# A two-layer graph network on one core: the last stage moved into the second layer's walk, the votes into the normalisation, the turning one body later

## The chip, the core and the metric
One core of a Trainium2 chip runs the whole program as one launch. The metric is the device time of one execution in microseconds (us), the median over several.

## The reference
12500 nodes with 128 features, 400000 edges sorted by their destination `dst`. Twice a layer is added to x:
```
h = relu(layernorm(x));  x = x + segment_sum(w_e * h[src], dst) @ W.T + b
h = relu(layernorm(x));  x = x + L1(h)
L1:  s, v  = h[:, :32] @ Wus, h[:, 32:] @ Wuv (three components)      up-table, one row a node
     per edge: weights = MLP(edge_attr_8): 8 -> 64 -> silu -> 64 -> silu -> 128
               message (256) = products of s[src], v[src], edge_attr_4 and the weights
     out = segment_sum(message, dst) / 10 @ [Wos, Wov]                 256 -> 128
```
The second layer's sum has 256 values a node, so its last linear map needs a finished node, that is, all edges of that node.

## The kernel before
**Names.** A tile is 128 edges. G = 5 tiles are an item, BODY = 5 items a body, CH = 5 bodies a macro, M = 25 macros the walk of one layer (625 items, 125 bodies). A block is 128 nodes; there are 98. SBUF holds `arena` (98 blocks of x; in the second layer the edge tables are laid over it) and `agg` (two planes of the sums, 12544 columns each). An item covers at most W = 64 nodes, whose first is in `base_i`.

**Setup.** SP loads x in four parts, then the first edge data and 42 small weights. ACT's queue issues `dst` (d1), its 4-byte bounds (`raw_bounds`, two transfers of 625 elements) and `w_t`. DVE (`row_stats`, `row_scales`) and ACT (`norm`, L431) normalise fourteen groups of seven blocks; SP stores them as h0_table (L301) and sets `table_ready`. Then DVE votes (L647 to L659): is dst sorted, does each item fit in W nodes, do items follow closely. PE sums the votes; with all of them passed `passes` is 1, otherwise 196. All engines read it.

**Layer 1 (n = 0).** GpSimd gathers, tile by tile, 128 rows of the table by the indices in `picks` (L403), 25 buffers in `rows`, one body deep. A gather waits for `table_ready`, for its item's `picks` (ACT) and for the buffers' last use (`L.used`). PE multiplies the rows by `hot`, the matrix that DVE makes of destinations and weights (L735), DVE adds the 64 columns to `agg` (L720, `add_sums`). After items 0, 2 and 4 of a body a `step` closes one block: ACT copies sums, PE maps them, DVE adds x and takes statistics, ACT normalises, PE maps to the up-table, SP stores x1 (L312) and up (L317). Two steps and a last table row follow the walk.

**Layer 2 (n = 1).** `self.used` is here the semaphore `mixed`. PE makes the two hidden layers (L931, L937) for coming items, ACT applies silu (L486, L495), PE the edge weights (L948); ACT and DVE scale rows (L412, L787), DVE reduces and multiplies (`mix`: L809, L812), PE scatters (L1021), DVE adds 2 x 64 columns (L725). Weights and messages go by halves of two and three tiles. The order on each engine is written out by hand and held by counting semaphores.

**Turning.** Once a macro the edge data of the next are turned to one column a tile: SP loads them (L274, L279), DVE makes floats (L712), PE transposes in one round (layer 1) or six (layer 2) (L912 to L924), ACT copies out. This lies in the macro's first body.

**Last stage.** After the walk, in 14 groups of seven blocks: SP loads x1, ACT copies the sums (L412), PE maps (L1067), DVE adds x1 (L884), SP stores.

The loops that order the queues of GpSimd, and the end of SP's:
```
after(pool, pool_turn, L.picks_ready, BODY * (p * (NBODY + 1) + n) + j + 1)
after(pool, pool_turn, L.used, p * (NIT + 1) + seq + 2 if L.n == 0 else 2 * p * NIT + 2 * seq + 2)
```
Of the kernel before, what the change touches and what calls it, by code (L numbers as in the profile page):

```python
# [7 lines left out]
G = 5  # L8
# [17 lines left out]
def build_gnn(nc, x, src, dst, ea4, ea8, ew, W0, b, Wus, Wuv, A1, b1, A2, b2, A3, Wos, Wov, out):  # L26
# [4 lines left out]

    f32, i32, bf16 = mybir.dt.float32, mybir.dt.int32, mybir.dt.bfloat16
# [23 lines left out]
    STEPS = (0, 2, 4)  # L56
    NST = len(STEPS)
# [6 lines left out]
    with ExitStack() as ctx:  # L64
# [50 lines left out]
        falls = scratch[:, 0:1563].bitcast(bf16)[:, 0:C1 - 1]  # L115
# [20 lines left out]
        fin = arena[:, 0:4 * GW]  # L136
        fin_sums = rows[:, :, :].rearrange("p s d -> p (s d)")[:, 0:2 * GW]

        agg_planes = agg[:, :].rearrange("p (k n) -> p k n", k=2)
        HALVES = [(0, min(GW, 512)), (min(GW, 512), GW)]  # L140
        HALVES = [h for h in HALVES if h[1] > h[0]]
        NH = len(HALVES)
        blocks_in = lambda h: range(HALVES[h][0] // P, HALVES[h][1] // P)
        where = lambda g: (g * P // 512, g * P % 512)

# [8 lines left out]
        b_lin, b_turned, b_up = (bank[i][:, 0:P] for i in range(3))  # L154

# [3 lines left out]
        order_in = sem("order_in")  # L159
        w_t_in = sem("w_t_in")  # L160
# [21 lines left out]
        fin_out = sem("fin_out"); fin_stored = sem("fin_stored"); fin_saved = sem("fin_saved")  # L182
# [71 lines left out]
        def _(sp):  # L254
            rows_of = lambda table, t: table[ds(t * GW, GW), :].rearrange("(b p) d -> p b d", p=P)
            cut = lambda ap: ap.rearrange("p (b d) -> p b d", d=P)
            sp.wait_ge(x_zeroed, 1)
            for i, (a, z) in enumerate(X_PARTS):
                to = min(z * GB, NB - 1)
                sp.dma_start(cut(arena[:, a * GW:to * P]),  # L260
                             x[a * GW:to * P, :].rearrange("(b p) d -> p b d", p=P)).then_inc(x_in[i], 16)
            sp.dma_start(arena[0:TAIL, (NB - 1) * P:NB * P], x[(NB - 1) * P:N, :]).then_inc(x_in[-1], 16)
# [6 lines left out]
            def load_edges(L, prep, macro, ends=True, feats=True):  # L269

                after(sp, sp_turn, L.turned, L.rounds * prep + 1)
                if ends:
                    for to, of in edge_data[L.n]:
                        sp.dma_start(to, tiles(of)[ds(MT * macro, MT), :]).then_inc(L.meta_in, 16)  # L274
                if feats and L.n == 1:
                    items = ea8.rearrange("(i t b e) c -> i t b (e c)", b=16, e=8, t=G)
                    for q in range(PAIRS):
                        for k in range(2):
                            sp.dma_start(raw_ef[q:q + PAIRS * (IM - 1) + 1:PAIRS, :, k, :],  # L279
                                         items[ds(IM * macro, IM), min(2 * q + k, G - 1), :, :]).then_inc(L.ef_in, 16)  # L280

            def load_all_edges(L):

                with sp.Fori(0, passes) as p:
                    with sp.Fori(1, M) as macro:
                        load_edges(L, L.preps_before(p) + macro, macro)
                    load_edges(L, L.preps_before(p) + M, 0)
                    load_edges(L, L.preps_before(p) + PREPS, 0)
                after(sp, sp_turn, L.meta_in, 16 * 3 * (L.preps_before(passes) + 1))
                if L.n == 1:  # L290
                    after(sp, sp_turn, L.ef_in, 16 * 2 * PAIRS * (L.preps_before(passes) + 1))
# [27 lines left out]
            def store_body(p, m, c):  # L319
                n = m * CH + c  # L320
                for q, j in enumerate(STEPS):
                    t = (p * NBODY + n) * NST + q
                    item = n * BODY + j
                    block_at = lambda i: sp.value_load(block_i[0:1, ds(i, 1)], min_val=0, max_val=NODES - 2 * P)
                    store_x1(t, block_at(item + 1))
                    store_up(t, block_at(item if q == 0 else item - 1))

            with sp.Fori(0, passes) as p:
                load_edges(L, L.preps_before(p) + 1, 1)
                after(sp, sp_turn, L.blocks, p + 1)  # L330
                with sp.Fori(0, M - 2) as m:
                    store_body(p, m, 0)
                    load_edges(L, L.preps_before(p) + m + 2, m + 2)
                    with sp.Fori(1, CH) as c:
                        store_body(p, m, c)
                for m in (M - 2, M - 1):
                    store_body(p, m, 0)
                    load_edges(L, L.preps_before(p) + m + 2, 0)
                    with sp.Fori(1, CH) as c:
                        store_body(p, m, c)  # L340
            after(sp, sp_turn, L.meta_in, 16 * 3 * (L.preps_before(passes) + 1))

            done = passes * NBODY * NST
            sp.sem_inc(layers[1].turned, 1)
            load_edges(layers[1], 0, 0, feats=False)
            store_x1(done, LAST * P)
            store_up(done, sp.value_load(block_i[0:1, NIT:NIT + 1], min_val=0, max_val=NODES - 2 * P))
            store_x1(done + 1, (LAST + 1) * P)
            store_up(done + 1, LAST * P)
            store_up(done + 2, (LAST + 1) * P)  # L350
            after(sp, sp_turn, x1_stored, 16 * (done + 2))
            after(sp, sp_turn, up_stored, 16 * (done + 3))
            sp.sem_inc(table_ready, 1)
            load_edges(layers[1], 0, 0, ends=False)
            load_all_edges(layers[1])

            sp.wait_ge(layers[1].walked, 1)
            fin_x1 = lambda t: fin[:, ds((t % 2) * GW, GW)]
            fin_st = lambda t: fin[:, ds(2 * GW + (t % 2) * GW, GW)]

            sp.dma_start(cut(fin_x1(0)), rows_of(x1_table, 0)).then_inc(fin_x, 16)
            with sp.Fori(0, NBG - 1) as t:

                after(sp, sp_turn, fin_x, 16 * t + 16)
                after(sp, sp_turn, fin_out, NH * t + NH)
                sp.dma_start(cut(fin_x1(t + 1)), rows_of(x1_table, t + 1)).then_inc(fin_x, 16)
                sp.wait_ge(fin_out, NH * t + 2 * NH)
                sp.dma_start(rows_of(out, t), cut(fin_st(t))).then_inc(fin_stored, 16)
                after(sp, fin_saved, fin_stored, 16 * t + 16)
            sp.wait_ge(fin_out, NH * NBG + NH)  # L370
            st = fin[:, 2 * GW + (NBG - 1) % 2 * GW:][:, 0:GW]
            last = (NBG - 1) * GW
            sp.dma_start(out[last:last + GW - P, :].rearrange("(b p) d -> p b d", p=P),
                         cut(st[:, 0:GW - P])).then_inc(fin_stored, 16)
            sp.dma_start(out[last + GW - P:N, :], st[0:TAIL, GW - P:GW]).then_inc(fin_stored, 16)
            sp.wait_ge(fin_stored, 16 * (NBG - 1 + 2))
# [3 lines left out]
        def _(pool):  # L380
            nc.gpsimd.memset(ones[:, :], 1.0).then_inc(consts, 1)
# [5 lines left out]
            nc.gpsimd.memset(agg_all[:, 0:P + NODES], 0.0).then_inc(agg_zeroed, 1)  # L387
            pool.wait_ge(passes_ready, 1)
            passes = pool.value_load(small_i[0:1, 0:1], min_val=1, max_val=PASSES)

            for L in layers:
                pool.sem_inc(L.used, (G, 2 * G)[L.n])
                with pool.Fori(0, passes) as p:
                    after(pool, pool_turn, table_ready, L.n + 1)
                    with pool.Fori(0, NBODY) as n:
                        for j in range(BODY):
                            seq = n * BODY + j
                            after(pool, pool_turn, L.picks_ready, BODY * (p * (NBODY + 1) + n) + j + 1)
# [11 lines left out]
        def _(act):  # L410
            def copy(to, of, **k):
# [3 lines left out]
            act.dma_start(small_i[0:P - 1, 1:2], dst.rearrange("(r c) -> r c", r=P)[1:P, 0:1],  # L415
                          allow_slow_non_contiguous=True).then_inc(order_in, 16)
            bounds = dst.rearrange("(a i e) -> a i e", a=1, e=G * P)
            act.dma_start(raw_bounds[:, 0, :], bounds[:, :, 0], allow_slow_non_contiguous=True).then_inc(order_in, 16)
            act.dma_start(raw_bounds[:, 1, :], bounds[:, :, G * P - 1],
                          allow_slow_non_contiguous=True).then_inc(order_in, 16)  # L420
            act.dma_start(w_t[:, :], W0).then_inc(w_t_in, 16)

# [81 lines left out]

            def step(t, at):
# [10 lines left out]
            for L in layers:  # L516
                act.sem_inc(L.turned_out, 1)
                if L.n == 1:
                    act.sem_inc(L.mlp_out, 1)
                with act.Fori(0, passes) as p:  # L520
                    done = p * MLP_PASS
                    if L.n == 0:
                        after(act, act_turn, L.hot_ready, p * (NIT + 1) + 1)
                        after(act, act_turn, L.blocks, p + 1)
# [4 lines left out]
                    for j in range(BODY):  # L529
                        copy_picks(L, j, 0)  # L530
                    if L.n == 1:
# [3 lines left out]
                        for r in range(4):  # L535
                            silu_hidden1(L, r, 0, done + r)
                        silu_hidden2(L, 0, done + 4)

                    def walk_body(m, c):
# [28 lines left out]
                    with act.Fori(0, M) as m:  # L568
                        walk_body(m, 0)
                        tables_stand(L, p, m + 1)  # L570
                        with act.Fori(1, CH) as c:
                            walk_body(m, c)
# [522 lines left out]
```

## Time and profile before
| what | us |
|---|---|
| median of 3 runs (lowest, highest) | 8049.11 (8049.03, 8053.5) |
| the profiled execution's own time | 8050.12 |
| its span, first to last instruction | 8048.3 |
| GpSimd busy / PE busy / DVE busy / ACT busy | 5912.6 / 5938.9 / 4189.9 / 3337.8 |
| mean granted TensorE clock | 0.981 |

The shares of busy time are means over four different stages: setup, two walks of 3125 gathers each, last stage. The slices of the page show PE at 0.6 in the first walk and 0.8 in the second, GpSimd at 0.7 in both. Idle time has to be read stage by stage. In the rows L-numbers are lines of this kernel; the two numbers at the head of a timeline row are its start and length in us. A stretch gives the busy us of PE, PEld (weight loads), DVE, ACT and POOL (GpSimd) in this order, then the granted clock, the busy share of the DMA engines and GB/s.

### The profile page before, as it was taken

How to read it: one execution, taken by the hardware profiler on the slowest of the kernel's cores; microseconds unless marked ns; L12 is line 12 of the kernel's file. 1: busy time of each engine (PE TensorE's matmuls, PEld its weight loads, DVE VectorE, ACT ScalarE, POOL GpSimd, SP SyncE). 2: the span in 40 equal slices, each digit the busy share in tenths (PEclk: the TensorE clock that was granted, in tenths of full speed). 3: DMA queues.
4: the chain of work that ended last, by engine and by line, in shares of the span. 5: the costliest groups of instructions: out<-in, count | busy, mean ns of one | idle time of the engine just before them, and what ended most of it. 6: DMA issues, size and time to landing. Idle time of an engine off the chain costs nothing.

```text
span 8048.3 us, 162972 instructions
## 1 busy us (share of the span) xinstructions
PE 5938.9 (74%) x30223; PEld 4973.2 (62%) x30223; DVE 4189.9 (52%) x14666; ACT 3337.8 (41%) x10632; POOL 5912.6 (73%) x6258
## 2 busy tenths in 40 slices
PE   3666666666666666666688888888888888888887
PEld 2555555555555555555567777777777777777776
DVE  5333333333333333333356666666666666666664
ACT  2111111111111111111166766766676676677665
POOL 4777777777777777777667777777777777777773
PEclk9999999999999999999999999999999999999999
DMA  4222222222222222222222222222222222222223
GB/s 108 66 66 68 66 66 67 66 66 66 67 66 66 67 66 66 66 67 66 64 59 63 58 58 58 63 58 58 63 58 58 58 63 58 58 63 58 58 58 96
DMA packets 442047, 520.40 MB, mean 65 GB/s; under 512 B 182637, under 2 KB 335745, under 8 KB 441776
## 3 DMA queue, kind: packets, MB, share of 16 engines
q0 software_dynamic: 200000, 410.00, 19.7%
q1 hardware_dynamic: 240228, 107.51, 4.8%
q10 hardware_dynamic: 1676, 1.67, 0.1%
q14 instruction: 137, 1.12, 0.0%
q8 instruction: 6, 0.10, 0.0%
HBM read 456.42 MB, written 62.30 MB: 64 GB/s over the span
## 4 chain that ended last, share of the span: by engine, by line
POOL 42%; issue 29%; PE 15%; ACT 5%; DMA 3%; POOLq 2%; ACTq 2%; DVE 1%; DVEq 0%; SPq 0%; PEldq 0%
POOL rows L403 42%; PE bank L1021 4%; ACT arena L412 3%; PE bank L937 3%; PE bank L948 2%; PE bank L931 2%; DMA rows<-up_table,picks 2%; ACT arena L486 1%; POOLq L228 1%; PE bank L912 1%; PE bank L924 1%; ACTq L412 1%; PE bank L1004 1%; DMA out_dram<-arena 1%; ACT agg L431 0%
## 5 line engine op out<-in xcount | busy, mean ns | idle before, releaser
L403 POOL DMA_INDIRECT rows<-h_table,picks x3125 | 2952.3, 945 | 1040.4 <-issue 946.6
L403 POOL DMA_INDIRECT rows<-up_table,picks x3125 | 2948.9, 944 | 998.9 <-issue 918.9
L1004 PE MATMUL bank<-hot,rows 128*128 128x64 f32 x6250 | 1462.6, 421 | 871.6 <-DMA rows<-h_table,picks 856.3
L1004 PEld LDWEIGHTS bank<-hot,rows 128*128 128x128 f32 x6250 | 1385.8, 330 | 971.4 <-issue 916.5
L1021 PEld LDWEIGHTS bank<-hot,scratch 128*128 128x128 f32 x12500 | 1624.2, 198 | 303.3 <-DVE scratch L812 170.8
L412 ACT ACTIVATE arena<-rows,arena 128x128 f32<-128x128 f32 x6250 | 1784.8, 362 | 54.2 <-issue 18.9
L1021 PE MATMUL bank<-hot,scratch 128*128 128x64 f32 x12500 | 1607.0, 277 | 104.4 <-DVE scratch L812 104.2
L948 PE MATMUL bank<-a_pair,scratch 128*128 128x256 f32 (+1 forms) x3756 | 985.0, 372 | 0.0
L798 DVE TENSOR_REDUCE arena<-arena 128x64 f32<-128x192 f32 x1250 | 533.7, 427 | 857.5 <-ACT arena L412 839.3
L749 DVE TENSOR_TENSOR scratch<-bank,arena 128x128 f32<-128x128 f32 x377 | 109.8, 291 | 1636.9 <-PE bank L961 1636.9
L412 ACT ACTIVATE picks<-src_t 128x5 int32 (+1 forms) x1260 | 256.8, 204 | 1697.8 <-DMA rows<-h_table,picks 1135.1
L735 DVE TENSOR_SCALAR hot<-iota_free,dst_t,w_edge 128x64 f32<-128x64 f32 x3130 | 791.4, 340 | 115.4 <-issue 74.8
L787 DVE TENSOR_TENSOR arena<-rows,bank 128x128 f32<-128x128 f32 x2500 | 682.2, 314 | 311.1 <-DMA rows<-up_table,picks 306.8
L809 DVE TENSOR_TENSOR scratch<-arena,bank 128x384 f32<-128x384 f32 x1250 | 804.8, 644 | 0.3 <-PE bank L948 0.3
L931 PE MATMUL bank<-arena,a_blocks 128*128 (+1 forms) x2016 | 555.1, 399 | 217.1 <-ACT scratch L495 211.3
L966 PE MATMUL bank<-w_up,scratch 128*128 128x128 f32 x756 | 289.6, 487 | 535.0 <-DVE scratch L742 535.0
L937 PE MATMUL bank<-arena,a_pair 128*128 (+1 forms) x1254 | 566.9, 535 | 130.3 <-ACT arena L486 108.1
L948 PEld LDWEIGHTS bank<-a_pair,scratch 128*128 128x128 f32 x3756 | 639.6, 198 | 36.1 <-issue 0.6
L510 ACT ACTIVATE deviations<-spread 128x1 f32<-128x1 f32 x377 | 76.4, 203 | 1345.5 <-DVE spread L757 1345.5
L486 ACT ACTIVATE arena<-bank,b_col 128x480 f32 (+1 forms) x504 | 557.0, 1105 | 180.1 <-PE bank L931 176.9
L966 PEld LDWEIGHTS bank<-w_up,scratch 128*128 128x128 f32 x756 | 189.3, 311 | 635.0 <-issue 634.4
L931 PEld LDWEIGHTS bank<-arena,a_blocks 128*128 128x128 f32 x2016 | 361.8, 200 | 292.8 <-issue 133.9
(112 smaller groups left out, 4721.6 us busy)
## 6 DMA issues: line engine op xcount, KB each, us to landing
rows<-h_table,picks POOLq DMA_INDIRECT x3125
rows<-up_table,picks POOLq DMA_INDIRECT x3125
up_table<-scratch SPq DMA_DIRECT2D x378, 64.0 KB
x_table<-scratch SPq DMA_DIRECT2D x377, 64.0 KB
arena<-in_edge_attr_dram SPq DMA_DIRECT2D x162, 100.0 KB
arena<-in_edge_attr_dram SPq DMA_DIRECT2D x27, 250.0 KB
h_table<-agg SPq DMA_DIRECT2D x14, 448.0 KB, 6.2
arena<-x_table SPq DMA_DIRECT2D x14, 448.0 KB, 3.9
```

Of the source, the lines that this page charges most:

```text
L403: pool.indirect_dma_start(out=rows[:, s, :], out_offset=None, in_=L.table[:, :], in_offset=bass.IndirectOffsetOnAxis(ap=picks[:, s:s + 1], ...
L412: return nc.scalar.activation(to, of, ACT.Copy, **k)
L486: nc.scalar.activation(hid1[:, ds((n % 2) * BODY * PAIRS, BODY * PAIRS), :].rearrange("p q (b e) -> p e b q", e=NE8) [:, 2 * r:2 * r + 2], ...
L735: last = v.tensor_scalar(hot[:, THIRD[j], t, :], iota_free[:, :], dst_t[:, ds(col + t, 1)], w_edge[:, ds(col + t, 1)], ALU.is_equal, ALU.mult)
L787: last = v.tensor_tensor(scaled[g][:, :, :, 5 + i, :].rearrange("p c k u -> p k c u"), rows[:, G * j + a:G * j + z, :].rearrange("p k (c u ...
L798: v.tensor_reduce(scaled[g][:, 0, :, 4, :], scaled[g][:, 1, :, 5:8, :].rearrange("p k i u -> p k u i"), axis=AX.X, op=ALU.add).then_inc(L. ...
L809: v.tensor_tensor(msg[g][:, :, 1:4, :], four[:, :, 1:4, :], wts[:, 0].unsqueeze(2).to_broadcast([P, 2 * (z - a), 3, MUL]), ALU.mult)
L931: last = mm(b_mlp[:, 16 * BODY * PAIRS * i:16 * BODY * PAIRS * (i + 1)], a1_blocks[:, 2 * r + i, :], ef_t[:, :, ds((n % (2 * CH)) * BODY * ...
L937: mm(b_mlp[:, 0:PAIRS * P].rearrange("p (q e) -> p q e", q=PAIRS), a2_pair[:, :], hid1[:, ds((n % 2) * BODY * PAIRS + PAIRS * j, PAIRS), : ...
L948: last = mm(to[:, :, 64 * (2 * q - a):64 * (2 * q - a + k)], hid2[:, THIRD[j], q, :], a3_pair[:, :].rearrange("p (h x) -> p h x", h=2)[:, ...
L1004: last = mm(b_sums[j][:, 0:W], rows[:, G * j + t, :], hot[:, third, t, :], start=t == 0, stop=t == G - 1)
L1021: last = mm(b_sums[j][:, W * half:W * (half + 1)], msg[g][:, 2 * k + half, :, :].rearrange("p c u -> p (c u)"), hot[:, third, a + k, :], s ...
```

## The change
Four parts:
1. **Setup.** The three bound transfers and `w_t` move from ACT's queue to GpSimd's. GpSimd subtracts neighbours of d1 (`falls`, int32, in the second plane of `agg`) after its own clearing. DVE votes on the bounds before the first tile, on the order after tile 3 and judges after tile 5. Two votes are stricter: three successive item starts within 128 nodes, the last item in the last block. DVE clears the plane after `make_blocks`, and `w_out` is made there.
2. **Change of layer.** One closing step instead of two; SP issues feature loads between the last stores; the second layer's first picks are those that the first layer's last body copied.
3. **Last stage.** Items 0 and 3 of each body of layer 2 carry a step: ACT stages 256 columns of sums (`stage_last`, behind the first half's scaling), PE maps them behind the first scatter and edge weights (`last_linear`), DVE adds x1 at the item's end (`add_x1`), SP stores the block and loads the next x1. `make_blocks` also runs in layer 2, and DVE's `add_sums` waits for the staging. Two blocks are left after the walk.
4. **Turning** goes to each macro's second body, DVE's floats behind the first.

```diff
-    STEPS = (0, 2, 4)
+    STEPS = ((0, 2, 4), (0, 3))
@@ sync
+                    else:
+                        store_out(t, block_at(item))
+                        load_x1(block_at(item + (steps + (BODY,))[q + 1] - j))
+                    if prep is not None and q == 0:
+                        load_edges(L, prep, macro)
+                        if L.n == 1:
+                            load_feats(L, macro, 0, 2)
+                    elif prep is not None and L.n == 1:
+                        load_feats(L, macro, 2, 2 * PAIRS)
...
+            load_edges(layers[1], 0, 0)
+            load_feats(layers[1], 0, 0, 3)
+            store_up(done, LAST * P)
+            store_x1(done, (LAST + 1) * P)
+            load_feats(layers[1], 0, 3, 4)
+            store_up(done + 1, (LAST + 1) * P)
+            load_feats(layers[1], 0, 4, 6)
+            after(sp, sp_turn, x1_stored, 16 * (done + 1))
+            after(sp, sp_turn, up_stored, 16 * (done + 2))
+            sp.sem_inc(table_ready, 1)
@@ gpsimd
+            pool.dma_start(small_i[0:P - 1, 1:2], dst.rearrange("(r c) -> r c", r=P)[1:P, 0:1],
+                           allow_slow_non_contiguous=True).then_inc(bounds_in, 16)
+            bounds = dst.rearrange("(a i e) -> a i e", a=1, e=G * P)
+            pool.dma_start(raw_bounds[:, 0, :], bounds[:, :, 0], allow_slow_non_contiguous=True).then_inc(bounds_in, 16)
+            pool.dma_start(raw_bounds[:, 1, :], bounds[:, :, G * P - 1],
+                           allow_slow_non_contiguous=True).then_inc(bounds_in, 16)
+            pool.dma_start(w_t[:, :], W0).then_inc(w_t_in, 16)
...
+            pool.wait_ge(order_in, 16)
+            nc.gpsimd.tensor_tensor(falls, d1[:, 0:C1 - 1], d1[:, 1:C1], ALU.subtract).then_inc(fallen, 1)
@@ scalar, layer 2, between the two halves' scaling
+                                if j in STEPS[1]:
+                                    seq = n * BODY + j
+                                    t = (p * NBODY + n) * NSTS[1] + STEPS[1].index(j)
+                                    after(act, act_turn, L.added, p * (NIT + 1) + seq + 1)
+                                    at = act.value_load(block_i[0:1, ds(seq, 1)], min_val=0, max_val=NODES - 2 * P)
+                                    stage_last(t, at)
@@ vector
+            vote_bounds()
             for i, (a, z) in enumerate(X_PARTS):
...
+                    if t == 3:
+                        vote_order()
+                    if t == 5:
+                        judge()
...
+            def add_x1(t, sums, x1, to, loads, stores):
+
+                after(dve, dve_turn, fin_x, 16 * (loads + 1))
+                after(dve, dve_turn, fin_stored, 16 * stores)
+                dve.wait_ge(fin_ready, t + 1)
+                v.scalar_tensor_tensor(out=to, in0=sums, scalar=INV_OUT, in1=x1, op0=ALU.mult, op1=ALU.add
+                                       ).then_inc(fin_out, 1)
@@ tensor, layer 2
+                            if j == BODY - 1:
+                                after(pe, pe_turn, fin_out, (p * NBODY + n + 1) * NSTS[1])
                             scatter(0)
                             edge_weights(L, p, seq + 1, (j + 1) % BODY, 0)
+                            if j in STEPS[1]:
+                                if j == 0:
+                                    after(pe, pe_turn, L.added, p * (NIT + 1) + seq + 2)
+                                last_linear((p * NBODY + n) * NSTS[1] + STEPS[1].index(j))
                             hidden2(L, n + (j + 2) // BODY, (j + 2) % BODY, now + min(2 * j + 1, 8))
...
                     with pe.Fori(0, M) as m:
                         walk_body(m, 0)
+                        walk_body(m, 1, turns=True)
```

## Rows read from the trace of the kernel before
**Rows 1.** The span in stretches: length, busy us by engine, clock, DMA
```profile
55.90:80.20 24.30, 0.87 (x3) 0.61 (x3) 14.73 (x36) 9.82 (x28) 0.00 (x0) 1.00 0.94 265
...
4035.00:7952.60 3917.60, 3432.14 (x20665) 2878.90 (x20664) 2590.11 (x7537) 2704.98 (x8251) 2948.88 (x3125) 0.96 0.23 59
...
7961.60:8048.30 86.70, 53.72 (x393) 51.04 (x392) 17.22 (x33) 26.48 (x28) 0.00 (x0) 0.90 0.51 148
```

**Rows 2.** Groups of instructions, GpSimd: busy us, mean ns, idle before
```profile
L403 POOL DMA_INDIRECT rows<-up_table,picks x3125 | 2948.9, 944 | 998.9 <-issue 918.9 <-DVE scratch L812 42.8 <-ACT picks L412 37.2
```

**Rows 3.** Who waited for whom: us in total, times, longest
```profile
PE bank L931 <- ACT scratch L495: 211.3, 276, 1.8
...
POOL rows L403 <- DVE scratch L812: 42.8, 86, 6.7
```

**Rows 4.** Timeline of the setup
```profile
13.58 11.10 ACTq L421 DMA_DIRECT2D w_t<-in_L_gnn_W_dram  x1
...
55.92 19.67 SPq L301 DMA_DIRECT2D h_table<-agg  x14
...
60.69 3.41 DVE L647 TENSOR_TENSOR scratch<-rows 128x3124 bf16<-128x3124 int32 x1
...
67.58 0.16 DVE L649 TENSOR_TENSOR small<-rows,small_i 127x1 f32<-127x1 int32 x1
...
71.44 0.14 DVE L659 TENSOR_SCALAR small<-small 1x1 f32<-1x1 f32 x1
...
82.81 10.51 DVE L837 MEMSET agg<- 128x12544 f32 x1 [6.39 <-issue]
93.24 0.42 DVE L679 TENSOR_SCALAR base_i<-base_f,flag 1x651 int32<-1x651 f32 x1
...
100.45 1.14 POOL L403 DMA_INDIRECT rows<-h_table,picks  x1 [88.27 <-ACT picks L412]
```

**Rows 5.** The normalising ACT line, and SP's table stores
```profile
L431 ACT ACTIVATE agg<-arena,scales x98: 477/478/492, 26.8 to 65.2; 128x128 f32<-128x128 f32 x98
...
DMA to landing us min/median/max: 3.1/6.2/6.3
```

**Rows 6.** Timeline of the change of layer
```profile
4019.31 0.37 SPq L317 DMA_DIRECT2D up_table<-scratch  x1
...
4024.34 3.06 SPq L317 DMA_DIRECT2D up_table<-scratch  x2
...
4028.82 6.92 SPq L279 DMA_DIRECT2D arena<-in_edge_attr_dram  x6
...
4035.07 0.94 POOL L403 DMA_INDIRECT rows<-up_table,picks  x1 [30.24 <-ACT picks L412]
...
4071.89 0.94 POOL L403 DMA_INDIRECT rows<-up_table,picks  x1 [5.91 <-DVE scratch L812]
```

**Rows 7.** Timeline of DVE, second macro of layer 2: items' messages
```profile
4220.87 0.35 DVE L812 TENSOR_TENSOR scratch<-arena,bank 128x192 f32<-128x192 f32 x1
...
4261.06 0.35 DVE L812 TENSOR_TENSOR scratch<-arena,bank 128x192 f32<-128x192 f32 x1
...
4266.61 0.35 DVE L812 TENSOR_TENSOR scratch<-arena,bank 128x192 f32<-128x192 f32 x1
...
4291.56 0.35 DVE L812 TENSOR_TENSOR scratch<-arena,bank 128x192 f32<-128x192 f32 x1
```

**Rows 8.** Timeline: two ACT copies, and the last stage's map on PE
```profile
3995.12 0.31 ACT L412 ACTIVATE scratch<-agg 128x128 f32 x1 [0.82 <-issue]
...
4041.34 0.42 ACT L412 ACTIVATE arena<-bank 128x300 f32<-128x300 f32 x1 [4.95 <-PE bank L912]
...
7977.67 3.39 PE L1067 MATMUL bank<-w_out,rows 128*128 128x128 f32 x28 [3.33 <-DVE arena L884]
```

**Rows 9.** Timeline: the last add of layer 2, the last store
```profile
7961.24 0.29 DVE L725 TENSOR_TENSOR agg<-bank,agg 128x128 f32 x1 [1.86 <-PE bank L1021]
...
8045.32 0.52 SPq L375 DMA_DIRECT2D out_dram<-arena  x1
```

More of the change, by code:

```diff
@@ L267, in _, with load_feats, load_edges @@
                          [(raw_ends[:, 0, :], src), (raw_ends[:, 1, :], dst), (raw_ea[0:MT], ea4)]]
-            def load_edges(L, prep, macro, ends=True, feats=True):
-                after(sp, sp_turn, L.turned, L.rounds * prep + 1)
[L272 to L291, printed above, removed]
+            def load_feats(L, macro, a, z):
+                items = ea8.rearrange("(i t b e) c -> i t b (e c)", b=16, e=8, t=G)
+                for i in range(a, z):
+                    q, k = i // 2, i % 2
+                    sp.dma_start(raw_ef[q:q + PAIRS * (IM - 1) + 1:PAIRS, :, k, :],
+                                 items[ds(IM * macro, IM), min(2 * q + k, G - 1), :, :]).then_inc(L.ef_in, 16)
+            def load_edges(L, prep, macro):
+                after(sp, sp_turn, L.turned, L.rounds * prep + 1)
+                for to, of in edge_data[L.n]:
+                    sp.dma_start(to, tiles(of)[ds(MT * macro, MT), :]).then_inc(L.meta_in, 16)
             sp.sem_inc(layers[0].turned, 1)
@@ L323, in store_body @@
+            def store_body(L, p, n, macro=None, prep=None):
+                steps = STEPS[L.n]
+                for q, j in enumerate(steps):
+                    t = (p * NBODY + n) * NSTS[L.n] + q
                     item = n * BODY + j
                     block_at = lambda i: sp.value_load(block_i[0:1, ds(i, 1)], min_val=0, max_val=NODES - 2 * P)
[L325 to L340, printed above, removed]
@@ L371, in _ @@
[L371 to L376, printed above, removed]
+                    if L.n == 0:
+                        store_x1(t, block_at(item + 1))
+                        store_up(t, block_at(item if q == 0 else item - 1))
+                    else:
+                        store_out(t, block_at(item))
+                        load_x1(block_at(item + (steps + (BODY,))[q + 1] - j))
@@ new lines, in _ @@
+            walk(layers[0])
+            done = passes * NBODY * NSTS[0]
+            sp.sem_inc(layers[1].turned, 1)
+            load_edges(layers[1], 0, 0)
[7 more added lines that the diff above has]
+            after(sp, sp_turn, up_stored, 16 * (done + 2))
@@ new lines, in _ @@
+            sp.sem_inc(table_ready, 1)
+            walk(layers[1])
+            done = passes * NBODY * NSTS[1]
+            sp.dma_start(last_x, x1_table[(LAST + 1) * P:NODES, :]).then_inc(fin_x, 16)
+            after(sp, sp_turn, fin_out, done + 1)
+            sp.dma_start(out[LAST * P:(LAST + 1) * P, :], fo).then_inc(fin_stored, 16)
+            after(sp, sp_turn, fin_out, done + 2)
+            sp.dma_start(out[(LAST + 1) * P:N, :], last_st[0:TAIL, :]).then_inc(fin_stored, 16)
+            after(sp, sp_turn, fin_stored, 16 * (done + 2))
@@ L966, in table_rows, with last_linear @@
                 mm(b_up, h_turn, w_up[:, :], start=True, stop=True).then_inc(up_done, 1)
+            def last_linear(t, to=b_fin, sums=fin_sums, staged=1):
+                after(pe, pe_turn, fin_staged, t + staged)
+                after(pe, pe_turn, fin_out, t)
+                for k in range(2):
+                    last = mm(to, sums[:, P * k:P * (k + 1)], w_out[:, k, :], start=k == 0, stop=k == 1)
+                last.then_inc(fin_ready, 1)
             pe.wait_ge(w_in, 16 * len(loads))
```

309 lines of the change are left out of this document (153 added, 156 removed).

## The prediction
> **What bounds the kernel now.** I read the page for shares, then the span in stretches, the gathers' group, who made GpSimd wait, and the timeline of the three places where GpSimd does not gather. The last gather ends at 7952.6, so the two edge walks are the whole kernel but for four pieces. The stretches [rows 1] show PE busy for 3432 of 3918 us in the second layer while GpSimd is at 2949, which looks like a TensorE bound. The gathers say otherwise [rows 2]: 3125 in each layer (the first layer's group is alike), 0.944 us each, and nearly all idle before them is "issue", 0.3 us a gather. GpSimd thus emits one gather every 1.25 us, one item (five gathers) every 6.24 us and one body (25) every 31.2 us, whatever the others do. Of its waits in the second layer for DVE's mixed messages, 42.8 us in 86 times [rows 3], 0.3 each is that ordinary gap, so 17 us are real. Outside both walks lie the setup (first gather at 100.45), the change of layer, the drain (7952.6 to 7961.5), and the last stage (86.7 us).
>
> **Setup.** The chain in [rows 4]: ACT is held until 24.7 by its own DMA issues, and its normalising runs from 26.8 to 65.7 [rows 5]; DVE ends its part at 60.7, when L647 starts, and votes until 71.6; the table stores start at 55.9, behind the small loads on SP's queue, and are issued by 75.6. The last, begun some 1.5 us before that, lands after 6.2 us [rows 5], at 80.2. DVE then clears a plane (10.5 us by its row, but L679 behind it starts 13 after the landing), makes the plan, and the first gather goes out 7.2 us after L679. The change puts the clearing behind the plan and the picks, and judges before normalising ends. Worked out:
> - The 4-byte bounds go to GpSimd's queue. DVE's first work is now the vote on them. From L649 to the end of L659 is 4.0 us [rows 4]; a longer reduction and one more pass of 0.8 make 5.5. No row shows when the bounds land from that queue. Below: the gathers' pace, 128 descriptors in 0.944 us, emits their 1377 by 11 and lands them by 13. Above: 30, behind everything, a landing of 6 us after the 24.7 at which ACT's issues end now. I take 18, since those issues show descriptors that trickle beside x. DVE then normalises from 23.5, ACT from 26 as now.
> - Two pauses on DVE, 3.4 + 0.3 for the reduction of the falls and 1.6 for the judgement: ACT ends some 4.5 us later, near 70, DVE's scales at 66. GpSimd's issues (11 us), its clearing (10.7 us for 12672 columns, in the page's small groups) and the subtraction must be done when DVE has had four tiles, about 34. For 3124 columns the clearing's rate gives 2.6 us, DVE's comparison took 3.4 (L647); no row bounds it above, but anything up to 10 is in time. I take 7, twice DVE's. The Trainium skill (GPSIMD Engine Reference, 3.1) gives 2.6 cycles per element for two inputs at its 1.2 GHz: by that estimate 6.8 us, and the sum would be the same.
> - Stores still start at 55.9 and are bound by the transfers, DMA 94% busy [rows 1]; ready at 80.2. The picks (66 + 2.7 for reading the pass count + 7.3) stand at 76, hidden under them. GpSimd needs 1.1 from its wait to a gather: first gather at 81.4. **Gain 19.0.** The cover is 4 us: bounds that land after 24 cost one for one, down to a gain of 7 at 30.
> - The clearing (13 us) now lies beside the first item's gathers; DVE is free at 94, the first item is summed at 91, and the buffers hold 25 gathers. No cost. w_out's making (1 us) lies there too.
>
> **Layer 1** keeps its 3125 steps: nothing in it is near GpSimd's pace.
>
> **Change of layer** [rows 6]. One of the three closing steps goes, 5.0 us by the distance of two table stores (4019.3, 4024.3), so the last store is issued at 4022 instead of 4027.1. SP then issues two feature loads of 1.2 us before it waits: table ready at 4024.9 against 4028.8. The picks already stand from the first layer's last body, so the gather follows at 4025.7 and not at 4035.07. **Gain 9.3.** The blocks of the second layer (six DVE passes, 4 us) lie beside the turning. The 26th gather waits for the first item's messages and goes at 4071.89 now. They stand sooner by the step's 5.0, by 0.6 of picks and by 2.2 of waiting for features that now come early, later by 0.7 for the staging: 4064.8. Due at 4056.9 (31.2 after the first), it stalls 7.9 (now 5.6). The first body is then free of turning and wins back 5; the second has it, with 40 us and its two steps for five items against 31.2 [rows 7], from a reserve that is all but empty: some 7 more. Stalls of 15 for 17. **Gain 2.**
>
> **Last stage inside layer 2.** Removed: 86.7 us after the final add. Left of it: two stagings, two maps, two adds, two stores. From 7961.5: ACT 0.3 + 0.42 + 0.42, PE 0.6, DVE 0.3, SP's issue 0.5, and from the last issue (8045.3) to the end 3.0 as now [rows 9]: 5.7. **Gain 81.0.**
> Added, twice a body: ACT 0.82 for a read of a register and its waits plus 0.42 for 128x256 (0.31 for 128 columns, 0.42 for 300 [rows 8]); PE four matmul records, a seventh of 3.4 us; DVE one add of 0.29 [rows 9]; SP one store and one load of 64 KB, of which the next step has at least 12 us. Per body that is 2.5 ACT, 1.0 PE, 0.6 DVE. What it costs is read from the pace of the items where GpSimd does not set it [rows 7]: five items that catch up take 24.9 us (4266.6 to 4291.6), five of a turning body 40.2 (4220.9 to 4261.1). A macro of five then needs 4 x 24.9 + 40.2 = 139.8 of GpSimd's 156.1: 3.26 us a body are free. In catching up PE has no gap, ACT about 0.7 an item. ACT's addition fits nearly into its gap and into the 1.0 us by which the second hidden layer is early for PE; PE's 0.5 does not: 0.6 a step, 1.2 a body. The two ends: 0 (all in gaps) and 2.4 a step (nothing overlaps: 1.24 + 0.5 + 0.3 and hand-overs), 4.8 a body. I take 1.2, since the records of PE stand without a gap. DVE's sum of the item waits for the staging: that ends 0.9 before it is due. So hidden, **cost 0**. Turning in the second body leaves the edge data a body more to land, behind SP's stores: no cost.
>
> **The sum.** 19.0 + 9.3 + 2 + 81.0 = 111.3 from the profiled run's 8050.1, whose span is 8048.3; that run stands 1.0 over the median, which I take off: 7937.8.
>
> **Rivals.**
> 1. *Late votes.* The bounds land near 30 or the falls after 45, and all tiles wait: gain of setup 7 to 0 instead of 19. For: ACT's issue of these very loads took up to 24.7 us. Against: they are first on an idle queue. 7950 to 7957.
> 2. *The clearing holds GpSimd.* DVE's 13 us memset now runs beside the gathers; if each blocks the other the first items come 12 later: 7950. Against: the walks are full of DVE work beside gathers, and their mean is 0.944 in both layers [rows 2]. The Trainium skill (SBUF — State Buffer, "Who interferes with whom") says that a two-port DVE instruction shuts GpSimd out and stalls its descriptors, which speaks for this rival; whether a memset is one, no run here shows.
> 3. *The item chain becomes the bound: the slower side.* The staging on ACT, the map on PE and the add run one after another in each step. Over 3.26 us added to a body, each further us costs 125. Slower than before from (111 + 16) / 125 = 1.0 more, 4.3 a body; at the end 4.8 it is 1.54 x 125 = 193 less 111: 8131. For: PE is already at 88% and waits 211 us for ACT's second hidden layer [rows 3], which the staging is put ahead of. Against: 4.8 needs no overlap at all. A middle case, 3.5 to 4 a body, gives 7970 to 8030.
> 4. *It falls into 196 passes.* The votes got stricter: three item starts within 128 nodes and a last one at 12416 or more. Worked out from the drawn dst, the widest is 124 and the last starts at 12459: excluded.
>
> **How the numbers follow.** Forecast 0.66; rival 1 0.14; rival 2 0.05; rival 3 0.15, of which 0.05 ends slower and 0.01 near the old time. The low end has bounds that land early and no second stall, and stores up to 2 us sooner: 7927. The high end takes in rivals 1 and 2 and the mildest of 3: 7966; left out are about 0.15. What this kernel's measurement tells from no change is about 0.2%, 16 us: faster 0.94, same 0.01, slower 0.05.
>
> **What would show it.** First gather of layer 1 at 81 (later, and ACT's first Relu past 28: rival 1; a gather row of several us: rival 2). First gather of layer 2 about 21 us after the last of layer 1, a first stall near 8. From the second macro on no wait of GpSimd above its gap; waits for DVE's mixed message there make rival 3. The end 5 to 7 us after the last add of layer 2. The forecast is wrong if the walk of the second layer is longer than 3920 us or the setup keeps its 100.

## The result, and the profile after

The changed kernel takes 7982.9 us (median of 4, 7982.8 to 7984.1) against 8051.2 for the kernel before beside it: a ratio of 0.9915, with a 95% interval of 0.9898 to 0.9933. It is 68 us faster. Forecast were 7937.8 us, 7927 to 7966 at the outside: the direction was right, and 45 us of the gain did not come. The profiled execution takes 7984.1 us (span 7982.3), 66.0 less than that of before. (Single executions of three of these kernels, the one before, h3 and k1, lie 15 to 21 us above their others; those of h3 and k1 are the profiled ones, and in them every gather takes some 3 ns more.)

Cut at GpSimd's gathers, the two spans differ like this (us; "change of layer" is from the start of the last gather of layer 1 to that of the first of layer 2):

| | before | after | gain | forecast |
|---|---|---|---|---|
| start to first gather | 100.45 | 79.09 | 21.4 | 19.0 |
| layer 1, first to last gather | 3903.4 | 3927.1 | -23.7 | 0 |
| change of layer | 31.2 | 24.3 | 6.9 | 9.3 |
| layer 2, first to last gather | 3916.6 | 3937.2 | -20.7 | 2 |
| last gather to the end | 96.7 | 14.6 | 82.1 | 81.0 |
| sum | | | 66.0 | 111.3 |

The three rows outside the walks are within 3 us of their terms. The two walks are not, and they lose alike. The costliest groups of the changed kernel say what happened (busy us, mean ns of one, idle before):

```profile
L416 POOL DMA_INDIRECT rows<-h_table,picks x3125 | 2975.8, 952 | 1010.4 <-issue 1009.4
L416 POOL DMA_INDIRECT rows<-up_table,picks x3125 | 2972.6, 951 | 988.9 <-issue 922.0
```

Before, the means were 945 (first layer) and 944 [rows 2]; now they are 952 and 951, in the layer without the last stage as in the layer with it. The gap behind each gather is still 0.305 us. To a tenth, the means went from 944.7 to 952.3 and from 943.6 to 951.2 ns: 7.6 ns on 6250 gathers are 47 us. Nothing waits longer; the bound itself has become slower. A total of idle and busy time hides that easily: it is seen only in the mean of one.

The stretches of the two walks and of the end say the same (length; busy us of PE, PE's weight loads, DVE, ACT and GpSimd, with counts; clock; DMA share; GB/s):

```profile
79.10:4006.20 3927.10, 2425.55 (x9058) 2023.98 (x9058) 1515.58 (x6775) 551.23 (x2195) 2974.87 (x3125) 1.00 0.25 66
4030.50:7968.70 3938.20, 3554.54 (x21665) 3072.73 (x21665) 2607.24 (x7785) 2778.35 (x8505) 2972.59 (x3125) 0.94 0.26 67
7977.80:7982.30 4.50, 1.27 (x10) 0.97 (x8) 0.58 (x2) 0.72 (x2) 0.00 (x0) 1.00 0.10 26
```

PE is busy for 122 us more than in [rows 1] (1000 records of the map, at a granted clock of 0.94 instead of 0.96) and hinders nobody: of GpSimd's waits from 4200 us on (total, times, longest), none is above its ordinary gap, so the last stage inside the layer costs the walk nothing.

```profile
POOL rows L416 <- issue: 863.9, 2834, 0.3
POOL rows L416 <- DVE scratch L859: 40.2, 132, 0.3
```

The setup of the changed kernel, in its timeline (start us, us, engine, line, what, releaser):

```profile
1.34 0.72 POOL L385 DMA_DIRECT2D small_i<-in_dst_dram  x1 [0.84 <-POOLq L1137]
2.06 0.71 POOL L388 DMA_DIRECT2D scratch<-in_dst_dram  x1
...
3.40 0.57 POOL L391 DMA_DIRECT2D w_t<-in_L_gnn_W_dram  x1
...
4.74 10.65 POOL L398 MEMSET agg<- 128x12672 f32 x1
13.07 0.16 DVE L656 TENSOR_TENSOR small<-rows,small_i 127x1 f32<-127x1 int32 x1 [9.28 <-DMA scratch<-in_dst_dram]
13.26 2.46 DVE L657 TENSOR_SCALAR base_f<-scratch 1x625 f32<-1x625 int32 x1
15.36 5.61 POOL L400 TENSOR_TENSOR agg<-rows 128x3124 int32<-128x3124 int32 x1
15.76 5.88 DVE L659 TENSOR_TENSOR scratch<-scratch,base_f 1x625 f32<-1x625 int32 x1
...
25.53 1.45 DVE L634 BATCH_NORM_STATS2 stats<-arena 128x6 f32<-128x128 f32 x7
...
53.89 20.16 SPq L292 DMA_DIRECT2D h_table<-agg  x13
...
68.18 5.47 ACT L436 ACTIVATE agg<-arena,scales 128x128 f32<-128x128 f32 x14
...
79.09 1.07 POOL L416 DMA_INDIRECT rows<-h_table,picks  x1 [58.12 <-issue]
```

GpSimd's four issues take 2.7 us, not 11, and the bounds stand at 13.07, the lower end of the forecast (18 was taken). What that won was lost at once: L657 takes 2.46 us where its like took 0.47 in the kernel before, and L659 5.88 where its like took 0.80. L657 ends 0.3 after GpSimd's clearing, L659 0.7 after GpSimd's subtraction. Run e2 below, which has the clearing but not the subtraction, shows that it is these two: its first pass still takes 3.02 and ends 0.3 after the clearing, its second takes 0.80 again.

```profile
4.72 10.65 POOL L398 MEMSET agg<- 128x12672 f32 x1
...
12.69 3.02 DVE L655 TENSOR_SCALAR base_f<-scratch 1x625 f32<-1x625 int32 x1
15.74 0.80 DVE L657 TENSOR_TENSOR scratch<-scratch,base_f 1x625 f32<-1x625 int32 x1
```

DVE normalises from 25.5, where the forecast had 23.5, and ACT ends at 73.7. Even so the table's stores start at 53.9 (before 55.9, [rows 4]) and the first gather goes at 79.09.

The change of layer:

```profile
4017.91 5.11 SPq L275 DMA_DIRECT2D arena<-in_edge_attr_dram  x3
...
4020.97 0.28 ACT L425 ACTIVATE scratch<-bank 128x128 f32<-128x128 f32 x1 [1.08 <-PE bank L1009]
...
4023.24 0.83 SPq L308 DMA_DIRECT2D up_table<-scratch  x1
...
4026.41 0.28 ACT L425 ACTIVATE scratch<-bank 128x128 f32<-128x128 f32 x1 [4.78 <-DMA up_table<-scratch]
...
4026.79 0.34 SPq L308 DMA_DIRECT2D up_table<-scratch  x1
...
4030.47 0.95 POOL L416 DMA_INDIRECT rows<-up_table,picks  x1 [23.31 <-issue]
...
4068.64 0.95 POOL L416 DMA_INDIRECT rows<-up_table,picks  x1 [7.08 <-DVE scratch L859]
```

The rows that the store of 4023.24 takes stood at 4021.25; three feature loads held SP's queue. ACT's next copy waits for that store to land, so the last store is as late: 4026.79, where the forecast's 4022, moved by the 2.3 us by which layer 1 ends later, would be 4024.3. The gather follows it by 3.7, as forecast. The first stall of layer 2 (7.08 against a gap of 0.30) is 6.8; forecast were 7.9.

And the end, from the last add of layer 2 (before: [rows 9]):

```profile
7977.48 0.29 DVE L764 TENSOR_TENSOR agg<-bank,agg 128x128 f32 x1 [1.85 <-PE bank L1074]
7978.11 0.42 ACT L425 ACTIVATE scratch<-agg 128x256 f32<-128x256 f32 x1 [2.00 <-DVEq L916]
...
7979.99 0.29 DVE L809 SCALAR_TENSOR_TENSOR zeros<-bank,w_t 128x128 f32<-128x128 f32 x1 [0.15 <-PE bank L1121]
7980.48 0.40 SPq L379 DMA_DIRECT2D out_dram<-zeros  x1
```

The add ends at 7977.8 and the span 4.5 later; forecast were 5.7.

### The profile page after: what moved, and what is told of

It reads as the page before. It is cut to its first block, busy times and chain, and to the rows that moved or that the text cites. A ratio compares the mean times of both kernels' runs of the same rounds, so it can differ in the third digit from the quotient of the medians.

```text
span 7982.3 us, 172075 instructions
## 1 busy us (share of the span) xinstructions
PE 6005.4 (75%) x30832; PEld 5116.3 (64%) x30832; DVE 4196.2 (53%) x14890; ACT 3380.2 (42%) x10847; POOL 5968.2 (75%) x6263
## 4 chain that ended last, share of the span: by engine, by line
POOL 41%; issue 27%; PE 20%; ACT 4%; DMA 2%; POOLq 2%; ACTq 2%; DVE 1%; DVEq 0%; SPq 0%
POOL rows L416 41%; PE bank L1074 6%; PE bank L991 4%; PE bank L974 3%; PE bank L980 3%; ACT arena L425 3%; DMA rows<-up_table,picks 2%; POOLq L229 1%; PE bank L955 1%; PE bank L1016 1%; ACTq L425 1%; PE bank L967 1%; ACT scratch L500 1%; ACT arena L491 1%; DVE scratch L859 0%
## 5 line engine op out<-in xcount | busy, mean ns | idle before, releaser
L974 PE MATMUL bank<-arena,a_blocks 128*128 (+1 forms) x2016 | 571.1, 409 | 269.6 <-ACT scratch L500 263.8
```

Source lines behind the costliest of these rows:

```text
L974: last = mm(b_mlp[:, 16 * BODY * PAIRS * i:16 * BODY * PAIRS * (i + 1)], a1_blocks[:, 2 * r + i, :], ef_t[:, :, ds((n % (2 * CH)) * BODY * ...
```

## The experiments

What had to be found is why a gather takes 8 ns more in both layers. GpSimd's own instructions ahead of the gathers differ in two things: four direct loads (plain transfers, without indices), and one integer subtraction. All times are medians; beside each run stands a run of the kernel before (8050.2 to 8051.2).

**1. Undo one or both** (theory A: the loads; B: the subtraction; C: neither). For each run the edit, and what was expected:

```diff
e1  -pool.dma_start(...) x4                 +act.dma_start(...) x4
e2  -nc.gpsimd.tensor_tensor(falls, ...)    +v.tensor_tensor(falls, ...)
e3  both
e4  in the kernel before: -act.dma_start(...) x4   +pool.dma_start(...) x4
```

> The changed kernel with the three bound loads and W0's load back on ACT's queue; GpSimd keeps the subtraction of the falls and issues no transfer of its own but the gathers. Theory A (direct loads issued by GpSimd leave each later gather 8 ns longer): the mean gather falls from 952 to 944 ns, 50 us less over 6250 gathers, and since the votes come late again the first gather goes out some 5 to 15 us later than 79: 7938 to 7948 us. Theory B (the subtraction on GpSimd leaves it slower) or theory C (neither; loop, layout or table): the gathers stay at 952 and the kernel takes 7988 to 7998 us.

> The changed kernel with the subtraction of the falls on DVE; GpSimd keeps the four direct loads. Theory A: the gathers stay at 952 ns, time within 5 us of 7983 (DVE has one more pass of 3.4 us in its fourth tile, but is no longer stretched by GpSimd's pass). Theory B: the gathers fall to 944 and the kernel takes 7930 to 7938 us. Theory C: 952, as A.

> The changed kernel with both undone: loads on ACT's queue, subtraction on DVE. Theories A and B: 944 ns, 7938 to 7950 us. Theory C: 952 ns and 7988 us or more, and the cause is outside GpSimd's setup.

> The kernel before with nothing changed but the queue of the four small loads (GpSimd's instead of ACT's). Theory A: gathers at 952 ns, 50 us more in the walks, less 0 to 8 us in the setup since ACT is free at 5 instead of 24.7: 8092 to 8101 us. Theories B and C: gathers at 944 ns, 8043 to 8051 us.

Measured: e1 7944.8 us, e2 7947.1, e3 7950.3, e4 8057.9. The gathers of e1, e2 and e4:

```profile
L409 POOL DMA_INDIRECT rows<-h_table,picks x3125 | 2953.2, 945 | 1022.3 <-issue 951.8
```
```profile
L414 POOL DMA_INDIRECT rows<-h_table,picks x3125 | 2959.2, 947 | 1015.2 <-issue 1015.2
```
```profile
L411 POOL DMA_INDIRECT rows<-h_table,picks x3125 | 2958.5, 947 | 1034.7 <-issue 943.9
```

C falls: it is GpSimd's setup. But so do A and B by themselves: e2 and e4 lie outside both of the ranges given for each. Taking away either one brings the gathers back; the loads alone leave 2 ns (e2, e4), the subtraction alone nothing (e1), both together 7 to 8. The first gather goes at 87.7 in e1 and 90.6 in e3, since the bounds land later from ACT's queue: the move of the loads is worth 8.6 us of setup and, with the subtraction behind them, costs 49 in the walks.

**2. Kind, place, length or order.** D: the number or place of GpSimd's instructions sets it. E: it is the pair, a direct load and a two-input pass.

```diff
f2  -nc.gpsimd.tensor_tensor(falls, ...)   +nc.gpsimd.memset(<one column>)   falls on DVE
f3  +nc.gpsimd.memset(<one column>)        ahead of the subtraction
f4  -pool.dma_start(<the three bounds>)    +act.dma_start(...)   only W0's load stays
h3  as f2, with nc.gpsimd.tensor_tensor(<one column>) for the memset
h4  as f4, W0's load behind the subtraction instead of ahead of it
```

> The changed kernel with its four direct loads on GpSimd, the subtraction of the falls on DVE, and in its place in GpSimd's stream a memset of one column with the same two semaphores. The number and order of GpSimd's instructions is that of the changed kernel. Theory D (it is the place or the number of GpSimd's instructions, whatever they do, that sets the pace of the gathers behind them): 952 ns a gather, 7983 to 7990 us. Theory E (it is the two-input integer operation together with direct loads): 945 to 947 ns as in the run with the subtraction on DVE, 7944 to 7950 us.

> The changed kernel with one more instruction in GpSimd's stream, a memset of one column ahead of the subtraction. Theory E: the gathers stay at 952 ns, 7981 to 7985 us. Theory D: they change, and the kernel takes some 7935 to 7950 us if they fall back to 944 to 946 ns.

> The changed kernel with the three bound loads on ACT's queue; GpSimd issues W0's load alone (128 rows of 512 bytes), and has the subtraction. Theory E: any direct load next to the subtraction gives 952 ns: 7988 to 7998 us. If it hangs on the loads of 4-byte elements, the gathers take 944 and the kernel 7942 to 7950 us. Theory D gives either.

> The changed kernel with its four direct loads on GpSimd and the falls on DVE, and on GpSimd an integer subtraction of one column (128x1) only. If the kind of instruction sets the pace of the gathers behind it, they take 952 ns and the kernel 7985 to 7991 us, however short it is. If the length of the pass does, they take 946 and the kernel 7944 to 7950 us.

> As the run with W0's load alone on GpSimd (952 ns, 7990.8 us), but with that load issued behind the subtraction instead of ahead of it. If it is the pair, in whatever order: 952 ns and 7988 to 7994 us. If the order decides (the first direct load finds GpSimd's memory as the subtraction left it, or the reverse): 944 to 946 ns and 7941 to 7950 us.

| run | GpSimd, in this order | mean gather, layers 1 and 2 (ns) | us |
|---|---|---|---|
| f2 | loads, memset of a column | 946.9, 945.5 | 7948.6 |
| f3 | loads, memset of a column, subtraction | 952.0, 951.1 | 7981.3 |
| f4 | W0's load, subtraction | 952.7, 951.4 | 7990.8 |
| h3 | loads, subtraction of one column | 955.1, 954.4 | 7982.6 |
| h4 | subtraction, W0's load | 944.9, 943.7 | 7943.8 |

```profile
L410 POOL DMA_INDIRECT rows<-h_table,picks x3125 | 2977.3, 953 | 1020.7 <-issue 950.8
```
```profile
L410 POOL DMA_INDIRECT rows<-h_table,picks x3125 | 2952.9, 945 | 1021.7 <-issue 951.5
```

The lines are those of f4 and h4. D falls with f2 and f3. E holds and is narrowed: one load is enough (f4), one column is enough (h3), and the order decides (h4 and f4 have the same instructions; h4's load comes behind all of GpSimd's setup). h3's other three times, 7979.6 to 7983.9, fit 952 ns; they lie just below the 7985 to 7991 expected.

**3. In the kernel before, without the rest of the change.** To e4 a subtraction whose result nothing reads is added ahead of the clearing:

> The kernel before with the four small loads on GpSimd's queue and, added there, a subtraction of dst by dst (128x3124 int32) whose result nothing reads; nothing else of the change. If a direct load and a two-input integer pass on GpSimd are all that it takes: gathers at 951 to 952 ns in both layers and 8095 to 8106 us (8057.9 with the loads alone, and 5 to 6 ns more a gather are 31 to 38, plus up to 8). If the rest of the change has a part in it: 946 ns and 8056 to 8066 us.

Measured 8093.2 us, ratio 1.0053 (1.0036 to 1.0070), just below the 8095 expected:

```profile
L415 POOL DMA_INDIRECT rows<-h_table,picks x3125 | 2975.1, 952 | 1022.9 <-issue 951.9
L415 POOL DMA_INDIRECT rows<-up_table,picks x3125 | 2972.4, 951 | 995.7 <-issue 932.5
```

It takes nothing else of the change to make the gathers slow.

**4. The change of layer.** On top of e1:

```diff
-load_feats(0, 3); store_up; store_x1; load_feats(3, 4); store_up; load_feats(4, 6); release
+load_feats(0, 2); store_x1; store_up; load_feats(2, 3); store_up; load_feats(3, 5); release; load_feats(5, 6)
```

> The first experiment (loads on ACT's queue) with two feature loads instead of three ahead of the closing table store, one between the two stores, two behind the last and one behind the second layer's release. My theory of the change of layer is that the third feature load, 3.1 to 3.3 us on SP's queue, held the last but one table store 2.0 us, and with it the last: from the last gather of layer 1 to the first of layer 2 it falls from 24.05 to about 22 us, and the first stall of layer 2 stays near 7 or grows by as much as comes late for the turning of the features. The kernel: 7943 us, 2 below the 7945 of that run. Rival: the stores were bound by their landing behind the features' bytes, not by the issue; then 24 stays.

Measured 7942.7 us, and 22.9 us from the last gather of layer 1 to the first of layer 2, where e1 has 24.05: 1.15 less, not 2. The timeline of the run:

```profile
4003.43 1.74 SPq L275 DMA_DIRECT2D arena<-in_edge_attr_dram  x2
4005.40 2.84 SPq L303 DMA_DIRECT2D x_table<-scratch  x1
...
4008.36 0.35 SPq L308 DMA_DIRECT2D up_table<-scratch  x1
```

Now it is a store of 64 KB whose issue takes 2.84 us, behind two feature loads. So it is not the third feature load as such that is slow to issue: behind the first two, this store is slow too. That the feature loads ahead of the stores hold SP's queue stands; that the third one alone did it was wrong. Whether fewer of them ahead would give back more was not tried.

**5. The bounds from ACT's queue, but voted on after four tiles** (on top of g1):

```diff
-vote_bounds()          # ahead of the first tile
 if t == 3:
+    vote_bounds()
     vote_order()
```

> The version to beat both: no direct load on GpSimd (so the gathers keep 944 ns), the feature loads shifted as in the run before, and DVE votes on the bounds after its fourth tile instead of ahead of the first, since from ACT's queue they land at 29. DVE and ACT then normalise from about 26 and DVE is done near 71, as in the changed kernel: first gather at 79 to 82 instead of 87.5, and with the walks of the run before 7935 to 7938 us. Rival: ACT, held by its issues to 22 and by a table load, or the table's stores, keep the first gather at 85 or later: 7940 us or more.

Measured 7938.3 us, just over what was expected; first gather at 80.93, gathers of 945.0 and 943.6 ns. Its timeline shows the stretching of DVE once more, on another line:

```profile
12.15 5.38 POOL L394 TENSOR_TENSOR agg<-rows 128x3124 int32<-128x3124 int32 x1
...
13.50 4.06 DVE L642 TENSOR_SCALAR spread<-moments 128x7 f32<-128x7 f32 x1
```

A pass over 7 columns, 0.17 us at other times, ends at 17.56, and GpSimd's subtraction at 17.53.

**6. Is it the order of first use?** One subtraction of one column goes ahead of GpSimd's direct loads, and with it the memset of `ones` that it reads; all else is as in the changed kernel (k1), or with the shifted feature loads (k2). k3 has the loads of e4 behind all of GpSimd's setup.

```diff
k1, k2  +nc.gpsimd.memset(ones, 1.0)      (moved from behind the loads)
        +nc.gpsimd.tensor_tensor(<one column>, ones, ones, ALU.subtract)
         pool.dma_start(...) x4
k3       nc.gpsimd.memset(agg ...)
        +pool.dma_start(...) x4
```

> The changed kernel with one subtraction of a single column put on GpSimd ahead of its four direct loads; the long subtraction and everything else as they are. If it is the order of the two kinds' first use that sets the pace of the gathers, they take 944 to 946 ns again and, with the first gather at 79 to 80, the kernel 7930 to 7946 us. If any two-input pass behind a direct load does it, first or not: 952 ns and 7981 to 7985 us.

> The same with the feature loads of the change of layer shifted (1.2 us of gain where it was tried before). Under the order theory 7929 to 7945 us, the best of all versions if the gathers take 944 and level with the version that votes after four tiles (7938.3) if they take 946; else 7980 to 7984 us.

> The kernel before with the four small loads on GpSimd's queue, but behind its memset, iota and affine select and the clearing instead of ahead of them. Ahead of them they made the gathers 946.7 and 945.5 ns and the kernel 8057.9 us. If each kind of GpSimd instruction that is first used behind a direct load adds to the gathers: 944.7 and 943.6 ns as before, and 8044 to 8050 us, since ACT is free early. If direct loads add those 2 ns by themselves: 946 ns and 8054 to 8061 us.

Measured: k1 7937.3 us, k2 7934.5 (7934.3 to 7937.0; ratio 0.9857, 0.9841 to 0.9874), k3 8047.1. The order in k2, and the gathers of k2 and k3:

```profile
0.36 0.11 POOL L1141 MEMSET const-bfloat16-1.0<- 128x1 bf16 x1
...
0.79 0.20 POOL L386 MEMSET ones<- 128x128 f32 x1 [0.29 <-POOLq L1141]
1.08 0.19 POOL L388 TENSOR_TENSOR scratch<-ones 128x1 int32<-128x1 int32 x1
1.47 0.74 POOL L390 DMA_DIRECT2D small_i<-in_dst_dram  x1 [0.20 <-issue]
...
4.12 0.22 POOL L398 IOTA iota_free<- 128x64 f32 x1
```

```profile
L420 POOL DMA_INDIRECT rows<-h_table,picks x3125 | 2953.1, 945 | 1010.0 <-issue 1008.5
L420 POOL DMA_INDIRECT rows<-up_table,picks x3125 | 2949.2, 944 | 986.3 <-issue 931.7
```
```profile
L411 POOL DMA_INDIRECT rows<-h_table,picks x3125 | 2952.7, 945 | 1035.3 <-issue 945.3
```

It is the order. 0.2 us of a subtraction whose result nobody needs gives back all that the walks had lost, with the first gather still at 79. (k1's profile shows 947 and 946; its other three times, 7934.9 to 7937.4, are close to k2's.) One reading is not excluded by a run of its own: the memset of `ones` moved too, and no run has it ahead of the loads without the subtraction. Against it speaks that memsets of one column, like the first row above, stand ahead of GpSimd's loads in every one of these programs, the slow ones too. k3 shows that the smaller 2 ns go as well when the loads come behind the memset, the iota and the select. But in k2 iota and select stand behind the loads, as in e2 and e4, and the 2 ns are gone nevertheless; which instruction has to come first for them is open. k2 is the best version found, 48 us faster than the changed kernel and 116 faster than the one before.

## Why the prediction was wrong, point by point

- **The step that failed** is "Layer 1 keeps its 3125 steps: nothing in it is near GpSimd's pace", and with it every use of that pace in layer 2. I asked who might make GpSimd wait, and took the 0.944 us of its own instruction [rows 2] as given, though the change puts two kinds of instruction into GpSimd's stream that it had not run before. The runs show the duration of the gather as a property of what GpSimd executed ahead: 944 ns, 946 with direct loads and no subtraction behind them (e2, f2, e4), 952 with one direct load ahead of its first subtraction. 7.6 ns on 6250 instructions are 47 us, where 45 are missing; the other terms came out 2 us better than forecast in sum. That k1, with gathers at the old pace, takes 7937.3 us where 7937.8 were forecast is in part luck: 2.4 us too little in the setup and 2.4 too much in the change of layer cancel.
- **No rival held it.** Rival 2 was the nearest, GpSimd slowed by another engine's work; it would have been a loss at one place, in one row of several us. The one that came is spread evenly and has no wait in it. The measured time even lies in the 7970 to 8030 of rival 3's middle case, and the sign "the walk of the second layer is longer than 3920 us" came true with 3937.2; but both were meant for an item chain that makes GpSimd wait, and it does not. The sentence "their mean is 0.944 in both layers" was read there as proof of safety, and it was the quantity at risk.
- **Setup, 19.0 forecast, 21.4 measured.** GpSimd's issues were sized by the gathers' pace (11 us); they took 2.7. The bounds landed at the lower end. The falls took 5.6, against 7 taken; two errors were covered. First, DVE's vote was costed at 5.5 by its own rows, and took 12.4 (from 13.07 to 25.5), because two of its passes stood still beside GpSimd's clearing and subtraction. The Trainium skill (SBUF — State Buffer, "Who interferes with whom") says that a DVE instruction in a two-port mode contends with GpSimd, and one with two SBUF inputs with a GpSimd instruction that reads SBUF, and that the second one to issue blocks until the first has finished. The rows agree for L659, which has two inputs and came 0.4 us behind the subtraction, and L657 ends as if blocked by the clearing; that it ran in a two-port mode, no row shows. I had used the rule in one direction only, DVE against GpSimd. Second, the table's stores started 2 us earlier than I had said, and the vote's delay stayed hidden under their transfers: in e2 ACT ends at 72.0 instead of 73.7, and the first gather goes at 78.98 instead of 79.09.
- **Change of layer, 9.3 forecast, 6.9 measured.** The last store was put at 4022 by the distance of two steps; the prediction counted the two feature loads that SP issues behind it, and not the four ahead of it, three of which delay even the last store but one. g1 recovered 1.15 of the 2.4.
- **Stalls, 2 forecast, 3.3 measured.** Over the ordinary gap GpSimd waited 16.6 us in the second layer before and 13.3 now: 6.8 at first, 6.5 in five waits that follow the second body's turning, and nothing afterwards.
- **Last stage, 81.0 and 82.1.** The terms of the forecast's 5.7 add up to 5.5; measured were 4.5. That the stage costs nothing inside layer 2 holds: no wait of GpSimd above its gap from the second macro on. Rival 3 did not come. The reserve did shrink: worked out from the starts and ends in the trace, a gather of the later macros finds its buffer free at least 3.9 us ahead, before 5.9.
- **Rivals 1, 2 and 4** are out. Rival 2's place is in the trace: DVE's clearing of a plane (10.5 us from 84.61) runs beside eight gathers of 0.95 us, and none of them is longer. As for rival 1, ACT's first Relu starts at 30.6, which I had written down as the mark of late votes, but the bounds were early; the mark could not tell late bounds from a blocked DVE.

## What to carry to other kernels

Where one engine's own instruction is the bound and runs thousands of times, its duration is a term of the sum like any other: ask whether the change alters what that engine ran before, and look at the mean of one first in the profile after. When a small loss is spread over everything, undo the changed instructions of that engine one at a time and then exchange their order; here a pair was needed and the order decided, and no wait showed it. And when work goes to an idle engine, ask in both directions who blocks whom while the two run.

## What the runs showed of the hardware

- GpSimd's gather of 128 rows of 512 bytes takes 944 ns or 952 according to the order in which GpSimd's kinds of instruction came earlier in the program, thousands of gathers before. Five programs with a direct load ahead of the first two-input pass (the changed kernel, f3, f4, h2, and h3 by its times) have 951 to 953; with the pass first (h4, k2) or no direct load (e1, e3, g1, h1) 944 to 945. Why is open: these runs show the rule, not what inside GpSimd lies behind it; a two-input pass of other types was not tried, nor a memset alone in its place ahead of the loads.
- Direct loads are issued by GpSimd in 0.6 to 0.7 us each, 625 elements of 4 bytes (L388, 0.71) like 128 rows of 512 bytes (L391, 0.57). ACT's queue takes 5.4 to 6.4 us for the former in e1, beside the load of x, but 8.3 for the latter right behind them, so it is not the size of the pieces alone.
- The subtraction of 128x3124 int32 takes GpSimd 5.38 us alone and 5.61 beside DVE's vote. The Trainium skill (GPSIMD Engine Reference, 3.1) gives 2.6 cycles per element for two inputs, by which the estimate was 6.8; the rows are 21% and 17% below it and decide.
- Beside GpSimd's clearing or subtraction, DVE passes of 0.17 to 0.80 us took 2.5 to 5.9 and ended within 0.7 us of GpSimd's end (L657 and L659 of the changed kernel, L642 of h1). A pass over 7 columns in h2 (L631), begun 0.2 us behind the clearing, took as long as that, 10.5 us. In e1, with nothing of GpSimd's beside them, L657 and L659 take 0.47 and 0.80. Not every pass is held: L656 took 0.16 us beside the clearing.
